# Places of split fp32 operand tiles relative to 256-byte lines in SBUF

### What does this kernel compute?

```python
m_left = einsum('bsh,oh->bso', h, W_left[l]); m_right = einsum('bsh,oh->bso', h, W_right[l])
u_left = einsum('bih,bjh->bij', h, m_left) / temper      # u_right likewise
u = u_left * adj_tri + u_left * diag_mask + u_right * swapaxes(adj_tri, 1, 2)
delta_exp_u = exp(u) * adj
attention = delta_exp_u / (sum(delta_exp_u, axis=2, keepdims=True) + 1e-10)
h_lin = einsum('bsh,oh->bso', h, W_lin[l]) + b_lin[l]
h = relu(_layer_norm(matmul(attention, h_lin), ln_a[l], ln_b[l]))
...
x = _layernorm(x + h)
```

### What was edited?

Both halves of a tile took one `start`; now each half has its own. In bytes behind a line of 256, upper and lower half: `wr` 64, 64 becomes 64, 192; `wl` 64, 64 becomes 64, 128; `wt` 0, 0 becomes 0, 128; `g` 64, 64 becomes 64, 192; `pt` 0, 0 becomes 64, 64; `ht` and `hl` keep 0, 0. The allocations of lower `wt` and of both `pt` grow by one line of 256 bytes.

```diff
-        def placed(name, start, *dims):
+        def placed(name, starts, *dims):
...
-            def one(part):
+            def one(part, start):
                 size = dims[0][0] * dims[0][1]
                 view = sb(f"{name}_{part}", [P, -(-(start + size) // LINE) * LINE], F32R)[:, start:start + size]
...
-            return {"hi": one("hi"), "lo": one("lo")}
-
-        wr = placed("wr", LINE // 4, (L, NH * H), (NH, H), (NH, P), (P, 1))
-        wl = placed("wl", LINE // 4, (L, NH * H), (NH, H), (NH, P), (P, 1))
-        wt = placed("wt", 0, (L, NH * H), (NH, H), (H, 1))
-        ht = placed("ht", 0, (HALVES, NH * S), (NH, S), (S, 1))
-        g = placed("g", LINE // 4, (NH, 2 * S), (2 * S, 1))
-        hl = placed("hl", 0, (NS, 7 * LINE), (HL, 1))
-        pt = placed("pt", 0, (NS, S), (S, 1))
+            return {part: one(part, start) for part, start in zip(("hi", "lo"), starts)}
+
+        wr = placed("wr", (LINE // 4, 3 * LINE // 4), (L, NH * H), (NH, H), (NH, P), (P, 1))
+        wl = placed("wl", (LINE // 4, 2 * LINE // 4), (L, NH * H), (NH, H), (NH, P), (P, 1))
+        wt = placed("wt", (0, 2 * LINE // 4), (L, NH * H), (NH, H), (H, 1))
+        ht = placed("ht", (0, 0), (HALVES, NH * S), (NH, S), (S, 1))
+        g = placed("g", (LINE // 4, 3 * LINE // 4), (NH, 2 * S), (2 * S, 1))
+        hl = placed("hl", (0, 0), (NS, 7 * LINE), (HL, 1))
+        pt = placed("pt", (LINE // 4, LINE // 4), (NS, S), (S, 1))
```

### What does the profiler show before the change?

How to read it: one execution, slowest core, us unless ns; L and a number is a source line. 1 busy time by engine, 2 the same in 40 slices (tenths; PEclk the granted TensorE clock), 3 DMA queues, 4 the chain that set the end, 5 groups by cost and what they waited for, 6 DMA issues and landing times.

```text
span 962.1 us, 18762 instructions
## 1 busy us (share of the span) xinstructions
PE 948.7 (99%) x6589; PEld 947.2 (98%) x6589; DVE 766.3 (80%) x1689; ACT 523.6 (54%) x1089; POOL 391.9 (41%) x422
## 2 busy tenths in 40 slices
PE   8999999999999999999999999999999999999995
PEld 8999999999999999999999999999999999999995
DVE  5887887778977788767897688877888778986787
ACT  4555555546545455455554565554655555554554
POOL 2223464235632355323563245622555315552252
PEclk9999999999999999999999999999999999999998
DMA  8753245233451335513444224532255332462101
GB/s 181 187 116 72 61 105 133 50 72 72 105 131 41 73 72 109 133 51 55 95 101 118 66 40 105 137 73 66 39 107 144 80 60 51 99 157 64 40 18 49
DMA packets 305453, 84.85 MB, mean 88 GB/s; under 512 B 268240, under 2 KB 305360, under 8 KB 305360
## 3 DMA queue, kind: packets, MB, share of 16 engines
q1 hardware_dynamic: 304016, 82.87, 38.2%
q10 hardware_dynamic: 1344, 0.79, 0.3%
HBM read 58.46 MB, written 25.17 MB: 87 GB/s over the span
## 4 chain that ended last, share of the span: by engine, by line
PE 97%; SPq 1%; DVE 1%; issue 0%; DMA 0%; POOL 0%; POOLq 0%; ACT 0%; DVEq 0%
PE proj L432 41%; PE proj L443 21%; PE score L454 21%; PE ctx_ps L469 14%; SPq L300 1%; DMA adj_tiles<-in_adj 0%; SPq L322 0%; SPq L345 0%; DVE stats L801 0%; POOL out_inv L987 0%; DVE masked L764 0%; PE spare L406 0%; SPq L327 0%; DVE zy L812 0%; POOLq L84 0%
## 5 line engine op out<-in xcount | busy, mean ns | idle before, releaser
L568 ACT CAST g_hi<-proj 128x512 fp32r<-128x512 f32 x192 | 112.8, 588 | 162.9 <-PE proj L432 162.9
L992 POOL TENSOR_TENSOR hl_lo<-hl_full,hl_hi 128x384 fp32r<-128x384 f32 x126 | 151.0, 1211 | 95.4 <-ACT hl_hi L573 95.4
L432 PE MATMUL proj<-ht_hi,wr_hi 128*128 128x256 f32 x576 | 161.2, 281 | 0.0
L432 PE MATMUL proj<-ht_hi,wr_lo 128*128 128x256 f32 x576 | 161.0, 280 | 0.0
L432 PE MATMUL proj<-ht_lo,wl_hi 128*128 128x256 f32 x576 | 160.8, 280 | 0.0
L432 PE MATMUL proj<-ht_lo,wr_hi 128*128 128x256 f32 x576 | 160.7, 280 | 0.0
L432 PE MATMUL proj<-ht_hi,wl_hi 128*128 128x256 f32 x576 | 160.6, 279 | 0.0
L432 PE MATMUL proj<-ht_hi,wl_lo 128*128 128x256 f32 x576 | 160.6, 279 | 0.0
L749 DVE TENSOR_TENSOR g_lo<-proj,g_hi 128x512 fp32r<-128x512 f32 x192 | 129.7, 675 | 14.0 <-ACT g_hi L568 13.0
L443 PE MATMUL proj<-wt_hi,ht_hi 128*128 128x384 f32 x384 | 128.9, 336 | 1.0 <-DVE g_lo L749 1.0
L454 PE MATMUL score<-g_lo,ht_hi 128*128 128x384 f32 x384 | 129.3, 337 | 0.0
(11 more groups left out here) (107 smaller groups left out, 2324.7 us busy)
## 6 DMA issues: line engine op xcount, KB each, us to landing
x_res<-in_x SPq DMA_DIRECT2D x32, 384.0 KB, 4.0
z_rows<-zy SPq DMA_DIRECT2D x32, 384.0 KB, 2.4
tiles<-z_rows SPq DMA_DIRECT2D x128, 96.0 KB, 3.1
tiles<-in_x SPq DMA_DIRECT2D x124, 96.0 KB, 3.3
out<-zy SPq DMA_DIRECT2D x31, 384.0 KB, 2.7
adj_tiles<-in_adj SPq DMA_DIRECT2D x128, 64.0 KB, 2.8
adj_stage<-in_adj SPq DMA_DIRECT2D x32, 256.0 KB, 3.3
w_stage<-in_L_gnn_W_lin SPq DMA_DIRECT2D x2, 576.0 KB, 6.5
```

What stands on the lines that cost most here:

```text
L432: last = nc.tensor.matmul(proj[c][:, at:at + S], w[a][:, s.layer, k, c, :], ht[b][:, s.half, k, :], start=(step == 0), stop=(step == len(s ...
L568: nc.scalar.copy(g["hi"][:, c, :], proj[c][:, :]).then_inc(g_hi_ready, 1)
L992: nc.gpsimd.tensor_tensor(hl["lo"][:, i, 0:H], hl_full[:, i, :], hl["hi"][:, i, 0:H].bitcast(F32), ALU.subtract).then_inc(hl_lo_ready, 1)
```

### How fast was the old version?

| | |
|---|---|
| median of 3 runs | 963.68 us (963.48 to 965.35) |
| profiled execution | 963.81 us, span 962.1 us |
| granted clock of TensorE | 0.997 |
| TensorE matmul (PE) busy | 948.7 us, 99% of the span, 6589 matmuls |
| weight loads (PEld) busy | 947.2 us |
| VectorE busy | 766.3 us (80%) |
| ScalarE busy | 523.6 us (54%) |
| GpSimd busy | 391.9 us (41%) |

### What was expected?

The prediction took TensorE to bound the kernel; context 1 us and projections 1.5 us made 2.5 us of gain from 963.7 us, so 961.2 us, range 953.5 to 966.5 us.

### Faster or slower?

About level: a run takes 0.38% more time than it did.

The kernel after the change takes 968.08 us (median of 7 runs, 967.88 to 968.56) against 963.68 us before (963.29 to 965.38, 7 runs): 1.0038 of the time, 95% interval 1.0028 to 1.0049, slower by 4.4 us. The traced execution took 968.29 us, with a span of 966.5 us.

What follows compares the result with a forecast made beforehand.

Steps and rivals of the forecast that it cites:

- TensorE's stream bounds the kernel and the other engines' writes stay off the path: Whole kernel: waits run along TensorE for 97% of the span; VectorE, ScalarE and GpSimd have slack.
- the place of the moving operand is worth nothing: Linear and scores: both run at 173.3 ns a matmul, so new places of lower wt and g give nothing.
- each matmul has its distance from its own operands, so that stages can be summed: All stages: per-matmul gains summed over 64 slots, context 1 us and projections 1.5 us, together 2.5 us.
- a lower stationary half in a better place closes 12 x 64 x 3.4 ns of the gap: First two projections: 2.6 us if 12 of 36 matmuls gain, 7.8 us if all do; taken as 1.5 us.
- the context gains 1 us from pt: Context: 2.5 ns a matmul above linear, 1.9 us over 64 slots at most, taken as 1 us.
- The way to the other side: Matmuls with lower stationary half: 18 a slot pay 3.4 ns more each, 3.9 us, 967.6 us; slower overall given 0.19.

### Why was the prediction wrong?

The main cause of the measured +4.4 us is the new place of the lower halves of `wr` and `wl`, the stationary weights of the projections. With these two put back and all else kept, the kernel took 959.49 us instead of 968.08 us, 8.6 us less and 4.1 us less than before the change. Lower `wl` at 128 bytes alone accounts for 5.1 us of it (962.95 us with it put back). They cover a gain: lower `g` moved alone brings 963.44 down to 957.39 us.

By stages, from the lengths in TensorE's timeline over 64 slots: with lower `wr` and `wl` put back the three projections are 10.1 us shorter than before the change, and the new places of the two take 11.4 us back, so that 1.3 us are lost there. The linear map loses 2.6 us by lower `wt` at 128 bytes (from 3.137 to 3.178 us a slot, and by as much with lower `wt` moved alone); the scores, which read the moved `g`, lose 1.7 us (0.9 us with lower `g` moved alone), and the context is 0.6 us shorter. Together, before rounding, that is 4.9 us, against 4.4 us by the spans. The kernel with only `wt` put back was not run.

- **That TensorE's stream bounds the kernel and the other engines' writes stay off the path.** This held: instructions and order are unchanged, VectorE's busy time went from 766.3 to 768.1 us, and the stages' lengths in TensorE's stream add up to the loss. It has a limit close by: with lower `g` moved alone the quicker projections ran into VectorE's lower half of `pt` in 21 of 60 slots, 3.1 us in all, and with lower `wt` moved alone TensorE waited 1.0 us for the lower half of `ht`.
- **That the place of the moving operand is worth nothing, since scores (g 64 bytes behind a line) and linear (wt on a line) both ran at 173.3 ns. This step failed.** Two equal averages do not show that a place is without effect, least of all when both halves of each tile had the same place. With lower `wt` moved alone linear went from 173.3 to 176 ns, in a repeating series of 170 to 181 ns, and the kernel to 967.26 us. Lower `wt` and lower `g`, both taken at nothing, stand in the whole change for 2.6 and 1.7 us of loss in the stages that read them, and `g` for a gain in others.
- **That each matmul has its distance from its own operands, so that stages can be summed. This step failed.** With lower `g` moved alone, the first two projections, which do not touch `g`, went from 117.8 to 113.3 ns. The profile before had the sign of it: its projections read the same tiles at the same addresses, and yet took 117.8 ns at the start of a slot and 114.4 ns behind the context. The prediction took this gap for one that a better place could close; it was a difference in what came before. In four of 60 slots of the kernel before, behind a context that ran otherwise, the third projection too stayed at 117.8 ns. Lower `wr` and `wl` moved cost 1.9 us on the kernel before (965.38 us) and 8.6 us where the other tiles are moved, because there they take away the quick pace that the other moves would have brought. A sum of single effects was +1.9 + 3.8 - 6.1 us = -0.4 us for these three, far from the measured +4.4 us.
- **That a lower stationary half in a better place closes 12 x 64 x 3.4 ns of the gap between 117.8 and 114.4 ns, taken as 1.5 us of gain. This term had the wrong sign.** The gap was winnable, and in one place it was won, but not by this: the `wr` matmuls at the start of a slot did go to 113.3 ns, as they did with lower `g` moved alone and `wr` and `wl` as before. The third projection went from 2.060 to 2.130 us, +4.5 us over 64 slots, because the new places lost it the pace that it had. The three projections together went 0.020 us a slot up, 1.3 us in all.
- **That the context gains 1 us from pt. This is not borne out.** Its mean went from 2.118 to 2.108 us, 0.6 us over 64 slots, which looks like the right size. But with lower `wt` moved alone, and `pt` as before, it was 2.110 us. In the median slot it went from 2.109 to 2.107 us, 0.1 us over 64 slots; the rest of the fall in the mean comes from slots at the start and end of a quad, where the context had started close behind the writing of lower `pt` and now mostly does not (second projection and context together lost 0.5 us by it before and 0.2 us after). No kernel with `pt` alone was run.
- **The way to the other side**, lower halves that collide with the moving `ht`, 3.9 us more, 967.6 us, came close to the measured 968.08 us by luck. It put the whole price on the 18 matmuls of a slot with a lower stationary half. The stages lost most in linear and scores, whose moved tiles are the moving ones, and in the projections the price is on a neighbour: `ht_lo,wl_hi` rose from 280 to 284 ns and `ht_hi,wl_lo` only from 279 to 280.

That the 256 to 768 bytes by which later tiles shift are the cause was excluded: with the allocations grown alone the kernel took 963.31 us, ratio 1.0000 (0.9991 to 1.0010). Left open is what makes the paces: why lower `wl` at 128 bytes keeps the stream at 114 to 123 ns and at 64 does not, and whether a tile's own place counts or its distance from the tile streamed beside it. Whether `g` and `wr` alone could be moved with gain was not run.

### What carries over to other kernels?

Where a stream of short matmuls has no gaps, measure the distance between starts by stage and by position in the stage: busy time hides it. Where the same matmuls on the same tiles have two lengths in one kernel, the place of the tiles alone cannot be the reason. The same matmul can run at two steady paces (here 113.3 and 117.8 ns), and a change to a tile can act in the next stage, which never reads it. So place operands by trying combinations of whole stages, put one tile back at a time when a set of moves loses, and do not add up single effects. Compare the median slot with the mean, which tells a change of pace from waits in a few slots.

### What did the runs show of the hardware that was not expected?

- For 256 columns at a granted clock of 0.996 to 0.997 the distance between starts was 113.3 or 117.8 ns in steady stretches, and 114 to 123 ns in unsteady ones; for 384 columns 173.3 ns steady, and 170 to 181 ns in a series of six with lower `wt` moved. In the kernel before, the third projection ran at the first pace in 56 of 60 slots and at the second in four. The Trainium skill, "TensorE: Matmul & The Clock Gate", section "Back-to-back issue gap", says that in a stream of loads and matmuls both set the spacing; no run here separates the two. Its formula for a single matmul gives an estimate of 109.2 ns for 256 columns; no run here came down to that in a steady stretch.
- Where a tile begins within a line of 256 bytes counted: in the whole change, lower `wl` at 128 bytes instead of 64 took 968.08 against 962.95 us. Shifts by whole lines of 256 bytes had no effect (963.31 against 963.44 us).
- Lower `g`, 128 bytes further in its line, slowed its own stage (3.119 to 3.133 us) and sped up the next two (2.116 to 2.040 and 2.120 to 2.066 us).
- One profiled execution, with lower `wr` and `wl` alone moved, ran at a granted clock of 0.557 from end to end and took 1576.88 us; nothing in it explains why. All three projections took 3.46 us there (3.460, 3.459 and 3.460), linear and scores 5.19 us each.
- A VectorE instruction (`ht_lo`, 128x768) took 0.95 us, and 1.85 us in two slots of the kernel with lower `wt` moved, where it ran beside GpSimd's `hl_lo`.
